# Exponent, inverse and clip of an FFN's blocks as operations with two SBUF tensors

### What does this kernel compute?

```python
x = x + xattn(layernorm(x), ctx, ctx)     # x (8,256,512), ctx (8,256,128); 32 query heads, 8 kv heads, softmax
h = layernorm(x)
inter = silu(mx(h) @ q_w(w_gate).T) * (mx(h) @ q_w(w_up).T)       # I = 2048
x = x + mx(inter) @ q_w(w_down).T
# mx: blocks of 32 along the row share a power-of-two scale, floor(log2(max|x|)) - 2;
# the scaled elements are rounded to 3 mantissa bits and clipped to +-7.5
```

### What was edited?

`exponent`, `inverse` and the clip are each written a second time with a tensor in place of the constant: a column of a new SBUF tile, set once by GpSimd and read again for every element. Exponent and inverse of u and y and the clip of y use these forms always, the clip of u only in the steps in which GpSimd also scales y. The weights keep the old forms.

```diff
+        mask = sb("mask", [P, 1], U32)
+        top = sb("top", [P, 1], U32)
+        floor8 = sb("floor8", [P, 1], F8)
...
+            gp.memset(mask[:, :], EXPONENT).then_inc(consts_set, 1)
+            gp.memset(top[:, :], (254 - 4) << 23).then_inc(consts_set, 1)
+            gp.memset(floor8[:, :], -7.5 / 64).then_inc(consts_set, 1)
...
+            def same(t, n):
+                return t[:, 0:1].broadcast_to([P, n])
+            def exponent_beside(out_, in_):
+                return ve.tensor_tensor(out_.bitcast(U32), in_.bitcast(U32), same(mask, in_.shape[-1]), ALU.bitwise_and)
+            def inverse_beside(out_, in_):
+                return ve.tensor_tensor(out_.bitcast(U32), same(top, in_.shape[-1]), in_.bitcast(U32), ALU.subtract)
+            def clip_beside(out_, in_):
+                return ve.scalar_tensor_tensor(out_, in_, 7.5 / 64, same(floor8, in_.shape[-1]), ALU.min, ALU.max, saturate=False)
+            dve.wait_ge(consts_set, 3)
...
-                    exponent(u_exp[vb % 2][:, :], u_max[:, :]).then_inc(u_exped, 1)
+                    exponent_beside(u_exp[vb % 2][:, :], u_max[:, :]).then_inc(u_exped, 1)
...
-                    inverse(u_inv[:, :], u_exp[vb % 2][:, :], 4).then_inc(u_inved, 1)
+                    inverse_beside(u_inv[:, :], u_exp[vb % 2][:, :]).then_inc(u_inved, 1)
...
-                    ve.tensor_scalar(u8c, u8, 7.5 / 64, -7.5 / 64, ALU.min, ALU.max, saturate=False).then_inc(u8c_done, 1)
+                    if tile(s, LAG_LN2 + 1) is not None:
+                        clip_beside(u8c, u8).then_inc(u8c_done, 1)
+                    else:
+                        ve.tensor_scalar(u8c, u8, 7.5 / 64, -7.5 / 64, ALU.min, ALU.max, saturate=False).then_inc(u8c_done, 1)
...
-                    ve.tensor_scalar(y8c, y8, 7.5 / 64, -7.5 / 64, ALU.min, ALU.max, saturate=False).then_inc(y8c_done, 1)
+                    clip_beside(y8c, y8).then_inc(y8c_done, 1)
...
-                    exponent(y_exp[:, :], y_max[:, :]).then_inc(y_exped, 1)
+                    exponent_beside(y_exp[:, :], y_max[:, :]).then_inc(y_exped, 1)
...
-                    inverse(y_inv[:, :], y_exp[:, :], 4).then_inc(y_inved, 1)
+                    inverse_beside(y_inv[:, :], y_exp[:, :]).then_inc(y_inved, 1)
```

More of the change, by code:

```diff
@@ L175, in build @@
         half_set = sem("half_set")
+        consts_set = sem("consts_set")
         w_max = sem("w_max")
```

### What did one profiled run look like?

The page is one execution under the profiler, slowest core; times in us unless marked ns, Lnnn a source line. Parts: engine busy times, 40 slices in busy tenths (PEclk is TensorE's granted clock), DMA queues, the critical chain, the costliest instruction groups (busy, mean ns, idle before and its releaser), DMA issues.

```text
span 600.2 us, 10496 instructions
## 1 busy us (share of the span) xinstructions
PE 467.5 (78%) x3344; PEld 236.8 (39%) x3344; DVE 514.8 (86%) x1001; ACT 366.1 (61%) x659; POOL 342.3 (57%) x380
## 2 busy tenths in 40 slices
PE   0426465477868789998998999899799989986675
PEld 0223233233433445454444545445454544442232
DVE  5997999998866599889979988999899887788784
ACT  7645443468758457765875776666566677743331
POOL 5785666555522076546555653745555476677664
PEclk9999999998899899999999999999999999999997
DMA  6496997523961933655191518138240000000000
GB/s 226 134 181 180 208 175 182 131 76 55 123 89 27 130 41 53 61 112 71 39 124 52 72 34 131 38 39 70 30 72 2 20 22 1 20 19 0 18 19 35
DMA packets 61877, 46.68 MB, mean 78 GB/s; under 512 B 3712, under 2 KB 52608, under 8 KB 61824
## 3 DMA queue, kind: packets, MB, share of 16 engines
q1 hardware_dynamic: 53264, 32.12, 34.6%
q10 hardware_dynamic: 8560, 13.90, 8.4%
HBM read 33.55 MB, written 12.06 MB: 76 GB/s over the span
## 4 chain that ended last, share of the span: by engine, by line
PE 37%; DVE 20%; issue 13%; POOL 11%; ACT 8%; DMA 7%; SPq 2%; ACTq 2%; POOLq 0%; DVEq 0%
PE abank L884 7%; DVE nm L643 6%; PE scores L816 5%; PE gate_ps L898 5%; PE wabs L940 5%; PE scores L834 5%; DMA kT<-q_scratch 5%; PE up_ps L907 4%; DVE wmax L619 3%; DVE ffn L697 3%; POOL ffn L408 2%; ACT pt L495 2%; POOL ffn L449 2%; ACTq L529 2%; DVE ffn L689 2%
## 5 line engine op out<-in xcount | busy, mean ns | idle before, releaser
L643 DVE TENSOR_REDUCE nm<-scores 128x2 f32<-128x512 f32 x256 | 173.0, 683 | 36.7 <-PE scores L816 35.6
L495 ACT ACTIVATE pt<-scores 128x512 f32<-128x512 f32 x256 | 150.5, 595 | 38.5 <-PE scores L834 35.8
L408 POOL TENSOR_TENSOR ffn<-ffn,u_inv 128x512 fp8e4<-128x512 f32 x64 | 67.1, 1049 | 119.9 <-DVE u_inv L629 119.3
L816 PE MATMUL scores<-kT,qT 96*128 96x256 bf16 x512 | 108.4, 301 | 32.4 <-ACT pt L495 24.2
L834 PE MATMUL scores<-qT,kT 99*128 99x512 bf16 x256 | 100.5, 393 | 2.4 <-DVE nm L643 2.1
L816 PEld LDWEIGHTS scores<-kT,qT 96*128 96x128 bf16 x512 | 49.9, 106 | 80.9 <-ACT pt L495 38.5
L449 POOL TENSOR_TENSOR ffn<-ffn,u_exp 128x512 bf16<-128x512 fp8e4 x64 | 67.0, 1048 | 23.8 <-DVE ffn L754 23.8
L417 POOL TENSOR_TENSOR ffn<-ffn,wscale 128x1024 bf16<-128x1024 bf16 x24 | 45.7, 1902 | 53.5 <-DVE ffn L703 53.5
L940 PE MATMUL wabs<-wT,ffn 128*128 128x512 bf16 x256 | 67.6, 387 | 10.3 <-ACT ffn L568 10.2
L884 PE MATMUL abank<-pt,va 128*32 128x256 f32 x1024 | 71.1, 397 | 1.4 <-ACT qTs L506 1.0
L907 PE MATMUL up_ps<-wT,ffn 128*128 128x512 bf16 x256 | 66.1, 380 | 4.9 <-DVE ffn L763 4.9
(11 more groups left out here) (82 smaller groups left out, 755.3 us busy)
## 6 DMA issues: line engine op xcount, KB each, us to landing
qT<-q_scratch SPq DMA_DIRECT2D x96, 128.0 KB, 5.7
q_scratch<-qTs SPq DMA_DIRECT2D x8, 960.0 KB, 9.5
xr<-in_x SPq DMA_DIRECT2D x8, 512.0 KB, 8.3
out<-xr SPq DMA_DIRECT2D x16, 256.0 KB, 2.3
xr<-in_L_ffn_w_gate ACTq DMA_DIRECT2D x6, 512.0 KB, 4.3
kT<-q_scratch SPq DMA_DIRECT2D x48, 64.0 KB, 6.7
xr<-in_L_ffn_w_up ACTq DMA_DIRECT2D x5, 512.0 KB, 7.8
xr<-in_L_ffn_w_down ACTq DMA_DIRECT2D x5, 512.0 KB, 5.5
```

The lines of the kernel that those rows point to most:

```text
L408: gp.tensor_tensor(blocks(u8), blocks(u[v % 2]), spread(u_inv[:, :]), ALU.mult, saturate=False).then_inc(u8_done, 1)
L495: sc.activation(pt[g % 2][:, tc, hp * 512:hp * 512 + 512], s_bank["exp", 4 * g + n][:, :], ACT.Exp, scale=float(D) ** -0.5).then_inc(exp_d ...
L643: ve.tensor_reduce(nm[:, b % 2, c, h:h + 2], scores, AX.X, ALU.max, negate=True).then_inc(max_done, 1)
L816: last = te.matmul(s_bank["max", 4 * g + n][:, j * S:j * S + S], qT[b % 2][0:KROWS, G * kv + 2 * hp + j, c * P:c * P + P], kT[b % 3][0:KRO ...
```

### How fast was the old version?

| | |
|---|---|
| median of 3 runs | 603.73 us (601.92 to 604.62) |
| the profiled execution | 602.32 us, span 600.2 us |
| TensorE busy | 467.5 us (78%) |
| VectorE busy | 514.8 us (86%) |
| ScalarE busy | 366.1 us (61%) |
| GpSimd busy | 342.3 us (57%) |

### What happened to the run time?

The kernel now needs 0.89% more time.

The changed kernel took 608.12 us (median of 6 runs, 606.21 to 609.17) beside 602.83 us for the kernel before (6 runs, 600.29 to 604.62): a ratio of 1.0089, 95% interval 1.0062 to 1.0117, 5.3 us slower. Ratios are of fast runs alone; the only slow run of this case, 613.13 us, is in the median of the kernel in which TensorE waits for clips with a column in PSUM, but not in its ratio.

What follows compares the result with a forecast made beforehand. TensorE was taken to bound 240 to 540 us, VectorE and GpSimd handing over u and y the last 50 us. Clips cost 1 us in the last two tiles, 1.8 before: +2.8, 606.5 us, between 599.8 and 610.5.

Steps and rivals of the forecast that it cites:

- That the new forms wait too: Beside GpSimd, two SBUF inputs likelier wait as well; rival: they run freely, about 600.5 us; faster by over 0.5% 0.27.
- the sign: Whole kernel against the one before: slower by over 0.5% 0.40, within 0.5% 0.33, faster by over 0.5% 0.27.
- That nothing is won on exponent and inverse: Exponent and inverse of u and y: no gain if they still wait; rival: inverse from 1.19 to 0.17 us.
- The price of a clip: On VectorE, 32 clips cost 0.25 us more each, 8 us in all.
- The last two tiles: In the two last tiles the clips' extra time is on the path: 1 us.
- the share of the 14 tiles before: In the 14 earlier tiles about a quarter of the clips' 7 us gets through to TensorE: 1.8 us.
- from 480 to 540 as the prediction took it: Part of 240 to 540 us, where TensorE was taken as busy about 56 of every 60 us, VectorE about 54.

Runs made afterwards that it cites:

- second series: The whole change run once more, unaltered, against the kernel before: 605.74 us beside 602.04, ratio 1.0072 (1.0043 to 1.0100).

### Why was the prediction right on the way, and short on the size?

It forecast 606.5 us, 2.8 us slower; the medians are 608.12 and, in a second series, 605.74 us, ratios of 1.0089 and 1.0072.

**The main cause.** The clips that are written with a constant column as a second SBUF input still wait for the GpSimd operation beside them, and behind the wait they take a quarter of a microsecond more. In the last y step the clip of u went from 1.25 to 1.52 us and that of y from 0.89 to 1.15; all 80 clips together from 48.4 to 56.6 us. With these clips alone changed, the kernel took 606.03 us beside 602.52 (ratio 1.0051, 1.0028 to 1.0073). With the column in PSUM, so that only one input lies in SBUF, the same clips took 0.68 us beside GpSimd, and the kernel, whose tiles 11 to 13 kept the old clips and whose tiles 0 to 10 clip at another lower bound, 602.22 us beside 602.04 (1.0013, 0.9989 to 1.0038).

**That the new forms wait too** was the step on which the sign hung, and no row of the kernel before could show it. It held: an inverse beside GpSimd takes 1.19 us in either form, and the 16-column operations have the same mean, 250 ns. The Trainium skill, "SBUF — State Buffer", Who interferes with whom, says that an instruction with two SBUF inputs contends with a GpSimd instruction that reads SBUF, and one with a single SBUF input outside the two-port modes doesn't. The traces agree on both sides: 1.52 us with the column in SBUF, at most 0.69 us with it in PSUM. That the column is a single element, read again for all 512, did not keep the clip from waiting. The plain clip waited too (1.25 us) with one SBUF input; why, no run here separates.

**That nothing is won on exponent and inverse** held as well: with these alone changed the kernel took 602.60 us beside 602.52 (1.0002, 0.9979 to 1.0026).

**The price of a clip** was put at 0.25 us more, 8 us for all; measured were 8.2 us, of 31 clips and not 32, as tile 0's y step has no u. The old form does 512 columns in 0.43 us unhindered, the new in 0.68.

**The last two tiles** were priced at 1 us. Tiles 14 and 15 lost 0.5 us each in the second series and with the clips alone: that term was right.

**The step that failed is the share of the 14 tiles before.** It was put at a quarter of their 7 us, 1.8 us, because a row that loads the next scores showed TensorE waiting 0.41 us for the row maximum behind the y clip. The size came out near (1.6 us in the y steps of tiles 10, 12 and 13), but by luck, since place and mechanism were others. The row maxima of that step in the kernel before:

```profile
301.70 0.68 DVE L643 TENSOR_REDUCE nm<-scores 128x2 f32<-128x512 f32 x1
...
303.45 0.69 DVE L643 TENSOR_REDUCE nm<-scores 128x2 f32<-128x512 f32 x1 [1.07 <-PE scores L816]
```

The same step in the changed kernel:

```profile
304.90 0.68 DVE L653 SCALAR_TENSOR_TENSOR ffn<-ffn,floor 128x512 fp8e4<-128x512 fp8e4 x1
...
305.50 0.68 DVE L668 TENSOR_REDUCE nm<-scores 128x2 f32<-128x512 f32 x1
...
306.07 0.10 PEld L862 LDWEIGHTS scores<-qT,kT 99*128 99x128 bf16 x1 [0.41 <-issue]
306.07 0.39 PE L862 MATMUL scores<-qT,kT 99*128 99x512 bf16 x1
...
306.72 0.69 DVE L668 TENSOR_REDUCE nm<-scores 128x2 f32<-128x512 f32 x1 [0.54 <-PE scores L844]
```

The row maximum started at 301.70 us before and at 305.50 now, 3.80 later, but TensorE's next scores at 302.80 and 306.07, 3.27 later, which is the offset of the whole step. The gap of 0.41 us stands there as before, though the row maximum now ends at 306.18, after the scores have started: TensorE didn't wait for it. The row maximum's 0.53 us were taken out of VectorE's idle time ahead of its next one, which fell from 1.07 to 0.54 us.

From tile 1 to tile 8 only 0.5 to 0.6 us got through in all, in each of the three profiles with these clips in every tile, and 0.4 to 1.0 us came back by tile 10, at a place where TensorE waits for a load of kT (1.81 us in the kernel before, 0.86 with the change). The full price of 0.5 us a tile appears from tile 10 on, with the exception of tile 11, and not only in the last two tiles: with the new clips in the last five tiles alone, the ratio was already 1.0043 (1.0023 to 1.0062). This fits the windows of the kernel before (busy us of TensorE, its weight loads, VectorE, ScalarE and GpSimd), in which VectorE is busy for 54 of 60 us up to 480 us, but not from 480 to 540 as the prediction took it, where GpSimd has the more to do:

```profile
420.00:480.00 60.00, 55.42 (x437) 28.61 (x427) 54.10 (x113) 37.40 (x72) 32.59 (x40) 1.00 0.20 31
480.00:540.00 60.00, 55.92 (x418) 26.58 (x417) 47.35 (x96) 40.76 (x79) 41.64 (x50) 1.00 0.04 15
```

That this is the reason, and why tile 11 lost nothing, isn't shown.

**What the sum had no term for.** Clips of 0.5 us in five tiles give 2.7 us. The first series measured 5.3, the second 3.7. In both profiles of the whole change 2.8 to 4.3 us were lost ahead of the first y clip, beside stretches in which TensorE was granted half its clock or little more (0.50 and 0.57 from 170 to 180 us, 1.00 in the kernel before); in the first also at 576 to 584 us, where a gate or up product of four matmuls took 1.7 us and not 1.0, and about 1.1 us more were lost. Over the profiles of all eight kernels and series, the further the clock fell from 170 to 180 us, the later GpSimd started on y in tile 0: at 1.00 between 0.76 us earlier than in the kernel before and level with it (three profiles), at 0.85 and 0.66 by 1.06 and 1.17 us later, at 0.57, 0.53 and 0.50 by 2.84, 3.63 and 4.32 us later. The clips can't be its cause, as none of the new ones has run by then. The set-up of the constants lies ahead of that stretch, but with set-up, exponent and inverse in and the old clips, the clock there was 1.00 and the kernel as fast as before. So the loss ahead of tile 1 goes with the clock of the single run; what makes it fall there, no run shows. The mean clock of a run doesn't order the times: the runs of the kernel before spread from 599.4 to 606.2 us, at 0.989 and 0.977, and one at 0.943 took 602.0 us. How much of the 0.2 to 0.4% between the medians of the whole change and of the clips alone is spread of this kind is open.

### What carries over to other kernels?

An operation of VectorE that waits for GpSimd doesn't stop waiting when its constant is turned into an SBUF column: count the inputs that lie in SBUF, since the freely running two-input operations of this kernel all had one in PSUM. One SBUF input alone is no safeguard: the plain clip has one and took 1.25 us beside GpSimd. Before a form is changed, look whether the slow instances end just behind a GpSimd operation, and price the new form by its nearest row as if the wait stayed. And read a wait of TensorE's by whether its start moves with the releaser: here the row maximum named as the releaser came 0.53 us later within the step, and the start didn't move.

### What did the runs show of the hardware that was not expected?

A clip with a one-element column in SBUF as second input took up to 1.52 us beside GpSimd, with a column in PSUM 677 to 689 ns. The column in PSUM was fp32, that in SBUF fp8, and no run separates place and type; but the inverse, with its 32-bit column in SBUF, took 1.19 us beside GpSimd as well. GpSimd's own multiplications of 512 columns kept their mean of 1.05 us in all these kernels.

Taking the waits away in all tiles but 11 to 13 brought no gain over the kernel before, 602.22 beside 602.04 us, although the way from tile 14's y step to tile 15's got 0.58 us shorter; before tile 11 the shorter clips won nothing (0.02 us from tile 1 to tile 8). In the profile taken, a fall of TensorE's granted clock to 0.71 for 5 us stands beside a loss of 2.2 us.
